# One mask product per score bank, over both diagonals, in the score products' rounded 32-bit type

## The chip, the cores and the metric

The kernel runs on one core of one Trainium2 chip. The metric is device microseconds of one execution; the median of three runs is compared. TensorE is called PE below, VectorE DVE, ScalarE ACT, GpSimd POOL, SyncE SP.

## The reference, cut to what matters

One layer of two blocks over x of 8 batches, 512 tokens and 256 features, each block inside `x = x + layernorm(block(layernorm(x)))`. The first block is a gated convolution. The second is attention with 16 heads of 16 features and then a mixture of four experts, computed densely. The change touches the attention scores:

```python
q = _rms(heads(wq), qn_w)
k = _rms(heads(wk), kn_w)
scores = jnp.einsum('bhqd,bhkd->bhqk', q, k) * HD ** (-0.5)
causal = jnp.tril(jnp.ones((T, T), bool))
scores = jnp.where(causal[None, None], scores, -jnp.inf)
attn = jax.nn.softmax(scores, axis=-1)
```

In the reference T is 512 here, so each head has 4 by 4 tiles of 128 tokens, of which the 4 on the diagonal are partly masked and 6 are masked whole and never computed.

## The kernel before

The program has two phases. Phase one does the mixer and the attention, phase two the experts; only phase one changes.

Phase one goes through the batches in turns. A turn has 40 slots, `PU = NPAIR * UNITS`: 8 pairs of heads by 5 units. In one turn the attention of batch `att` is worked on together with the mixer of batch `mix`, two batches ahead, the q, k and v products of `qkv`, one ahead, and the last steps (`tail`) of the batch behind. Each engine has its own queue and meets the same slots in the same order, which the tables `FRONT` and `ODD` and the functions named `turn` write out by hand. Six of the eight turns that hold attention also hold a mixer.

The scores of a pair are computed twice. `scores_for_max` computes them as queries by keys into one of two PSUM banks `mx_bank`, for a pair two ahead; DVE takes the row maxima (`maxima`, L773 and L769), negates them (`minus_max`, L780, L782), PE transposes them (`max_transposed`, L972), ACT moves them (L555) and sends them by DMA into two rows of `qS` (`max_rows`, L560). Then `scores` computes keys by queries with those rows, so that the maximum is subtracted, into one of two banks `st_bank`, and ACT takes the exponential (`exps`, L566). `values_summed` (L994) multiplies them by v.

A pair's 20 computed tiles fill five banks, one for each unit. Units 0 and 2 are one row of four tiles (512 columns). Units 1 and 3 are rows of three tiles and of one (384 and 128 columns). Unit 4 is the rows of two tiles of both heads (256 and 256). The masking is done by PE: behind each row's product stands a second product, identity by mask, that adds -1e30 to the masked half of the diagonal tile. `q` and `k` are stored as rounded 32-bit numbers (`F32R`), identity and masks as 16-bit (`ident16`, `mask_q`, `mask_k`).

A bank is free again when DVE (`mx_read`) or ACT (`exp_done`) has read it; PE waits for that ahead of the unit that writes it. The next pair's first unit of `scores` waits for its DMA (`rows`). SP sends q and k of a pair four ahead (`stack`, L359 and L360), once `st_full` says that the pair whose place it takes has been used.

Of the kernel before, what the change touches and what calls it, by code (L numbers as in the profile page):

```python
# [128 lines left out]
def mixer_attention_experts(nc, d, scratch, out):  # L129
# [21 lines left out]
    with ExitStack() as ctx:  # L151
# [8 lines left out]
        with ExitStack() as first:  # L160
# [4 lines left out]
            ident = sb("ident", [P, P])  # L165
            ident16 = sb("ident16", [P, P], BF16)
            mask_q = sb("mask_q", [P, P], BF16)
            mask_k = sb("mask_k", [P, P], BF16)
            minus_half = sb("minus_half", [P, NT])
# [107 lines left out]
            def units(descending):  # L277


                w = (lambda i: (i + 1) * P) if descending else (lambda j: (NT - j) * P)  # L280
                full, three, two, one = (3, 2, 1, 0) if descending else (0, 1, 2, 3)
                res = []
                for h in range(2):
                    res.append([(h, full, 0, w(full))])
                    res.append([(h, three, 0, w(three)), (h, one, w(three), w(one))])
                res.append([(0, two, 0, w(two)), (1, two, w(two), w(two))])
                return res
# [35 lines left out]
            with nc.Block() as block:  # L323
# [67 lines left out]
                def _(pool):  # L391
                    pool.dma_start(x[:], of_batch(x_dram, 0)).then_inc(x_loaded, 16)
                    nc.gpsimd.memset(ident[:], 0.0)
                    nc.gpsimd.memset(mask_q[:], 0.0)
                    nc.gpsimd.memset(mask_k[:], 0.0)
                    nc.gpsimd.memset(minus_half[:], -0.5)
# [4 lines left out]

                    nc.gpsimd.affine_select(out=mask_q[:], in_=mask_q[:], compare_op=ALU.is_ge, fill=MASKED,
                                            base=0, pattern=[[-1, P]], channel_multiplier=1)
                    nc.gpsimd.affine_select(out=mask_k[:], in_=mask_k[:], compare_op=ALU.is_ge, fill=MASKED,
                                            base=0, pattern=[[1, P]], channel_multiplier=-1).then_inc(pool_pre, 1)
                    pool.wait_ge(pool_pre, 2)
                    nc.gpsimd.tensor_copy(ident16[:], ident[:]).then_inc(consts, 1)
                    link, xlink, ulink = Links(pool, pool_mix, 7), Links(pool, pool_x, 6), Links(pool, pool_u, 1)
# [473 lines left out]
                def _(pe):  # L882
# [69 lines left out]
                    def qk_transposes(t, b, c):  # L952
# [3 lines left out]
                        fb.now_full(transposes(bank, [qk_raw[:, i, c * P:(c + 1) * P] for i in range(NT)]), f"qt{c}")  # L956

                    def scores_for_max(b, pair, n):
                        s, k = pair % SLOTS, pair * UNITS + n
                        if n == 0:  # L960
                            pe.wait_ge(stacked[s], b * (NPAIR // SLOTS * 32) + (pair // SLOTS + 1) * 32)
                        pe.wait_ge(mx_read, b * PU + k + 1)
                        t = mx_bank[k % 2]
                        for h, i, c, w in MAX_UNITS[n]:
                            mm(t[:, c:c + w], qS[0:SR, s, h, i * P:(i + 1) * P], kS[0:SR, s, h, 0:w], start=True, stop=False)  # L965
                            last = mm(t[:, c + i * P:c + w], ident16[:], mask_q[:], start=False, stop=True)  # L966
                        last.then_inc(mx_full, 1)

# [5 lines left out]
                    def scores(b, pair, n):  # L974
# [5 lines left out]
                        for h, j, c, w in ST_UNITS[n]:  # L980
                            mm(t[:, c:c + w], kS[0:SR + 2, s, h, j * P:(j + 1) * P], qS[0:SR + 2, s, h, j * P:T], start=True, stop=False)  # L981
                            last = mm(t[:, c:c + P], ident16[:], mask_k[:], start=False, stop=True)  # L982
                        last.then_inc(st_full, 1)

# [545 lines left out]
```

## Time and profile before

| | |
|---|---|
| median of 3 runs | 1615.5 us (1615.43, 1615.5, 1623.36) |
| the profiled execution's own time | 1624.05 us |
| its span, first to last instruction | 1622.4 us |
| mean granted TensorE clock in it | 0.920 of full speed |
| PE busy | 1412.0 us, 87% |
| DVE busy | 814.0 us, 50% |
| ACT busy | 637.7 us, 39% |
| turns with attention | 159.7 to 918.3 us after the start |
| experts' first product | 962.9 us after the start |

A busy PE in this profile is not PE at its peak: a matmul's time includes the way through the array, and the next begins before it ends. What one product costs in a row of products is the step from its start to the start of the next. The granted clock has two levels here, 2.4 GHz (1.0) and 1.2 GHz (0.5).

### The profile page before, as it was taken

Reading aid. Unit: us, or ns where it says so; the run is one execution under the profiler, and the core shown is the slowest. Engines: PE = TensorE matmul, PEld = TensorE weight load, DVE = VectorE, ACT = ScalarE, POOL = GpSimd, SP = SyncE. Lnnn points to the kernel's source line nnn. Section 1 sums busy time; section 2 is a strip of 40 time slices with the busy share of each in tenths; the row PEclk is TensorE's granted clock in tenths of the full one; section 3 lists DMA queues with packets and bytes.
Section 4 is the critical chain, followed back from the end, with each engine's and each line's share of the span. In section 5 each row is a group of like instructions: output and inputs, shape, how many; then the busy total and the mean of one; then the engine's idle time right before and its main releaser. Section 6 shows DMA issues by size and latency. Waiting matters only on the chain. (4 is left out here: it accounts for less than half of the span.)

```text
span 1622.4 us, 23129 instructions
## 1 busy us (share of the span) xinstructions
PE 1412.0 (87%) x8000; PEld 1098.9 (68%) x8000; DVE 814.0 (50%) x1974; ACT 637.7 (39%) x1108; POOL 260.0 (16%) x362
## 2 busy tenths in 40 slices
PE   5466989989898898989968639999999999999997
PEld 4244756667566675755645337979797979797986
DVE  5565857678676776766634224242423232323322
ACT  3041554546455463553534235151515151515140
POOL 4252315132241412413000000000000000000000
PEclk9676999999989999898988859999999999999999
DMA  2013122322323223232322051010101010101000
GB/s 80 14 41 103 66 89 83 118 77 81 107 78 109 85 70 105 81 107 68 111 63 84 9 204 37 1 40 1 39 0 39 0 39 0 39 0 39 5 10 13
DMA packets 47517, 94.67 MB, mean 58 GB/s; under 512 B 4304, under 2 KB 26064, under 8 KB 47056
## 3 DMA queue, kind: packets, MB, share of 16 engines
q1 hardware_dynamic: 42832, 80.61, 15.3%
q0 software_dynamic: 3456, 12.58, 2.6%
q8 instruction: 38, 0.62, 0.2%
q10 hardware_dynamic: 1152, 0.52, 0.1%
q14 instruction: 39, 0.32, 0.1%
HBM read 59.63 MB, written 33.55 MB: 57 GB/s over the span
## 5 line engine op out<-in xcount | busy, mean ns | idle before, releaser
L566 ACT ACTIVATE pt<-bank 128x512 f32<-128x512 f32 x320 | 190.3, 597 | 163.8 <-PE bank L982 159.1
L773 DVE TENSOR_REDUCE mxs<-bank 128x1 f32<-128x512 f32 (+2 forms) x384 | 183.2, 507 | 96.3 <-PE bank L966 89.9
L965 PE MATMUL bank<-kS,qS 96*128 96x512 f32 (+3 forms) x512 | 192.0, 419 | 33.4 <-DVE mxs L773 27.4
L981 PE MATMUL bank<-qS,kS 98*128 98x512 f32 (+3 forms) x512 | 183.1, 402 | 38.4 <-DMA qS<-nmT 37.8
L965 PEld LDWEIGHTS bank<-kS,qS 96*128 96x128 f32 x512 | 110.6, 216 | 41.5 <-DVE mxs L773 21.3
L981 PEld LDWEIGHTS bank<-qS,kS 98*128 98x128 f32 x512 | 105.4, 206 | 49.0 <-DMA qS<-nmT 39.0
L1249 ACT ACTIVATE exact<-bank 128x512 f32<-128x512 f32 x80 | 47.9, 599 | 202.6 <-PE bank L1448 199.5
L1347 DVE TENSOR_TENSOR h_l<-exact,h_h 128x512 fp32r<-128x512 f32 x80 | 55.1, 692 | 132.7 <-ACT h_h L1250 132.3
L966 PE MATMUL bank<-mask_q,ident 128*128 128x128 bf16 x512 | 119.0, 242 | 0.0
L982 PE MATMUL bank<-mask_k,ident 128*128 128x128 bf16 x512 | 116.9, 239 | 0.0
L1362 DVE SCALAR_TENSOR_TENSOR xr_sb<-bank,wts,xr_sb 128x192 f32<-128x192 f32 x128 | 47.5, 413 | 129.2 <-PE bank L1462 129.2
L1448 PE MATMUL bank<-h_h,e_l_l 128*128 128x512 f32 x256 | 101.4, 396 | 0.0
L1448 PE MATMUL bank<-h_h,e_l_h 128*128 128x512 f32 x256 | 101.1, 395 | 0.0
L1448 PE MATMUL bank<-h_l,e_l_h 128*128 128x512 f32 x256 | 100.8, 394 | 0.0
L994 PE MATMUL bank<-pt,v 128*32 128x512 f32 (+3 forms) x1024 | 91.8, 507 | 7.7 <-PEq L106 7.7
L1256 ACT ACTIVATE hidden<-bank 128x512 f32<-128x512 f32 x96 | 57.5, 599 | 103.6 <-PE bank L1448 103.6
L982 PEld LDWEIGHTS bank<-mask_k,ident 128*128 128x128 bf16 x512 | 51.6, 101 | 54.2 <-issue 40.0
L935 PE MATMUL bank<-wout,sz 128*128 128x256 f32 x256 | 70.9, 430 | 18.1 <-DVE sz L706 18.1
L1462 PE MATMUL bank<-e_down_sb,hidden 128*128 128x192 f32 x512 | 84.5, 326 | 0.0
L1462 PEld LDWEIGHTS bank<-e_down_sb,hidden 128*128 128x128 f32 x512 | 83.1, 190 | 0.1
L966 PEld LDWEIGHTS bank<-mask_q,ident 128*128 128x128 bf16 x512 | 52.5, 103 | 41.3 <-issue 14.0
L480 POOL TENSOR_TENSOR sz<-sz,xc 128x512 f32<-128x512 f32 x32 | 39.6, 1267 | 219.7 <-ACT xc L528 219.7
(220 smaller groups left out, 3022.8 us busy)
## 6 DMA issues: line engine op xcount, KB each, us to landing
qS<-q_dram SPq DMA_DIRECT2D x64, 256.0 KB
kS<-k_dram SPq DMA_DIRECT2D x64, 256.0 KB
x_sb<-in_x POOLq DMA_DIRECT2D x8, 512.0 KB, 7.4
x_dram<-u POOLq DMA_DIRECT2D x8, 512.0 KB, 3.5
xr_dram<-xc POOLq DMA_DIRECT2D x8, 512.0 KB, 4.5
q_dram<-zT_h SPq DMA_DIRECT2D x16, 256.0 KB
q_dram<-zT_l SPq DMA_DIRECT2D x16, 256.0 KB
k_dram<-sq SPq DMA_DIRECT2D x16, 256.0 KB, 2.7
```

Source lines behind the costliest of these rows:

```text
L566: activation(pt[:, k % PTS, :], st_bank[k % 2][:], ACT.Exp).then_inc(exp_done, 1)
L773: last = nc.vector.tensor_reduce(m[:, h * 4 + i:h * 4 + i + 1], t[:, c:c + w], AX.X, ALU.max)
L935: last = mm(bank[:, i * D:(i + 1) * D], sz[:, c, tok], wout[:, c, :], start=(c == 0), stop=(c == IC - 1))
L965: mm(t[:, c:c + w], qS[0:SR, s, h, i * P:(i + 1) * P], kS[0:SR, s, h, 0:w], start=True, stop=False)
L966: last = mm(t[:, c + i * P:c + w], ident16[:], mask_q[:], start=False, stop=True)
L981: mm(t[:, c:c + w], kS[0:SR + 2, s, h, j * P:(j + 1) * P], qS[0:SR + 2, s, h, j * P:T], start=True, stop=False)
L982: last = mm(t[:, c:c + P], ident16[:], mask_k[:], start=False, stop=True)
L994: last = mm(bank[32 * q:32 * (q + 1), j * P:T], v[:, j, h * CH + pair, :], pt[:, (pair * UNITS + n) % PTS, c:c + w], start=(j == 0), stop= ...
L1256: UB.now_moved(activation(hid[kind][:, m, :], t[:], ACT.Gelu), 2 + n)
L1347: tt(split_into[name][1][:, m, :], exact[:, k % 2, :], split_into[name][0][:, m, :].bitcast(F32), ALU.subtract).then_inc(lo_ready, 1)
L1448: last = mm(t[:], w, moving[source][v][:, c, :], start=(c == 0 and j == 0), stop=(c == chunks - 1 and j == 2))
L1462: last = mm(t[:, i * DO:(i + 1) * DO], hid[e][:, c, tok], w[:, c, :], start=(c == 0), stop=(c == HC - 1))
```

## The change

Identity and masks become rounded 32-bit. The mask product is issued once for a unit, behind all its score products, by `add_masks`: over 128 columns where the unit has one row, over both diagonal tiles where it has two. For this the order of the rows in units 1 and 3 of `scores` is turned, so that the two diagonals lie side by side; in unit 4 they lie 256 columns apart and the output is given as two blocks of 128, with the mask repeated. The second product of a unit no longer starts an accumulation of its own (`start=(c == 0)`).

```diff
-            ident16 = sb("ident16", [P, P], BF16)
-            mask_q = sb("mask_q", [P, P], BF16)
-            mask_k = sb("mask_k", [P, P], BF16)
+            ident_r = sb("ident_r", [P, P], F32R)
+            mask_q = sb("mask_q", [P, P], F32R)
+            mask_k = sb("mask_k", [P, P], F32R)
...
-                    res.append([(h, three, 0, w(three)), (h, one, w(three), w(one))])
+                    if descending:
+                        res.append([(h, three, 0, w(three)), (h, one, w(three), w(one))])
+                    else:
+                        res.append([(h, one, 0, w(one)), (h, three, w(one), w(three))])
...
-                    nc.gpsimd.tensor_copy(ident16[:], ident[:]).then_inc(consts, 1)
+                    nc.gpsimd.tensor_copy(ident_r[:], ident[:]).then_inc(consts, 1)
...
+                    def add_masks(t, unit, diagonal, mask):
+
+                        at = [diagonal(i, c, w) for _, i, c, w in unit]
+                        if len(at) == 1:
+                            return mm(t[:, at[0]:at[0] + P], ident_r[:], mask[:], start=False, stop=True)
+                        step = at[1] - at[0]
+                        first = at[0] if step == P else 0
+                        both = t[:, first:first + 2 * step].rearrange("p (u c) -> p u c", u=2)[:, :, at[0] - first:at[0] - first + P]
+                        return mm(both, ident_r[:], mask[:].unsqueeze(1).to_broadcast([P, 2, P]), start=False, stop=True)
...
                         for h, i, c, w in MAX_UNITS[n]:
-                            mm(t[:, c:c + w], qS[0:SR, s, h, i * P:(i + 1) * P], kS[0:SR, s, h, 0:w], start=True, stop=False)
-                            last = mm(t[:, c + i * P:c + w], ident16[:], mask_q[:], start=False, stop=True)
-                        last.then_inc(mx_full, 1)
+                            mm(t[:, c:c + w], qS[0:SR, s, h, i * P:(i + 1) * P], kS[0:SR, s, h, 0:w], start=(c == 0), stop=False)
+                        add_masks(t, MAX_UNITS[n], lambda i, c, w: c + w - P, mask_q).then_inc(mx_full, 1)
...
                         for h, j, c, w in ST_UNITS[n]:
-                            mm(t[:, c:c + w], kS[0:SR + 2, s, h, j * P:(j + 1) * P], qS[0:SR + 2, s, h, j * P:T], start=True, stop=False)
-                            last = mm(t[:, c:c + P], ident16[:], mask_k[:], start=False, stop=True)
-                        last.then_inc(st_full, 1)
+                            mm(t[:, c:c + w], kS[0:SR + 2, s, h, j * P:(j + 1) * P], qS[0:SR + 2, s, h, j * P:T], start=(c == 0), stop=False)
+                        add_masks(t, ST_UNITS[n], lambda j, c, w: c, mask_k).then_inc(st_full, 1)
```

PE's queue at slot 28 of a turn (unit 3 of a pair), before. The product behind `<-` that stands first is the one that streams, the second is the one whose weights are loaded; L981 is `scores`, L965 `scores_for_max`, L982 and L966 are their masks.

```order
L890 MATMUL bank<-wqkv_h,hT_l 128x256
L981 MATMUL bank<-qS,kS 128x384
L982 MATMUL bank<-mask_k,ident 128x128
L981 MATMUL bank<-qS,kS 128x128
L982 MATMUL bank<-mask_k,ident 128x128
L962 REGISTER_ALU
L965 MATMUL bank<-kS,qS 128x384
L966 MATMUL bank<-mask_q,ident 128x128
L965 MATMUL bank<-kS,qS 128x128
L966 MATMUL bank<-mask_q,ident 128x128
```

The same place in the changed kernel, where the lines are numbered anew (L993 and L978 the scores, L969 `add_masks` for two diagonals, L965 for one).

```order
L893 MATMUL bank<-wqkv_h,hT_l 128x256
L993 MATMUL bank<-qS,kS 128x128
L993 MATMUL bank<-qS,kS 128x384
L969 MATMUL bank<-mask_k,ident_r 128x256
L975 REGISTER_ALU
L978 MATMUL bank<-kS,qS 128x384
L978 MATMUL bank<-kS,qS 128x128
L969 MATMUL bank<-mask_q,ident_r 128x256
```

Four products of 128 columns became two of 256, and the narrow row of `scores` moved ahead of the wide one. The next place is slot 29 (unit 4), before and then in the changed kernel.

```order
L981 MATMUL bank<-qS,kS 128x256
L982 MATMUL bank<-mask_k,ident 128x128
L981 MATMUL bank<-qS,kS 128x256
L982 MATMUL bank<-mask_k,ident 128x128
L962 REGISTER_ALU
L965 MATMUL bank<-kS,qS 128x256
L966 MATMUL bank<-mask_q,ident 128x128
```

```order
L993 MATMUL bank<-qS,kS 128x256 x2
L969 MATMUL bank<-mask_k,ident_r 128x2x128
L975 REGISTER_ALU
L978 MATMUL bank<-kS,qS 128x256 x2
L969 MATMUL bank<-mask_q,ident_r 128x2x128
```

Here too each unit has one mask product fewer, with an output of two blocks of 128. In units 0 and 2 the order stays, and only the type of the mask product changes. The queues of DVE and ACT hold the same instructions in the same order as before, and nothing is issued by another queue.

## Rows read from the trace of the kernel before

**Rows 1.** The page, busy time and instructions of each engine.

```profile
PE 1412.0 (87%) x8000; PEld 1098.9 (68%) x8000; DVE 814.0 (50%) x1974; ACT 637.7 (39%) x1108; POOL 260.0 (16%) x362
```

**Rows 2.** Stretches: from:to length, busy of each engine, clock, DMA share, GB/s.

```profile
355.50:456.00 100.50, 90.87 (x601) 65.64 (x601) 71.69 (x174) 50.41 (x87) 29.91 (x42) 0.95 0.28 90
762.70:851.70 89.00, 69.50 (x507) 48.78 (x506) 46.87 (x114) 37.46 (x72) 1.42 (x4) 0.87 0.29 90
```

**Rows 3.** The same view, one turn (456.0 to 555.2) in seven stretches.

```profile
456.00:482.50 26.50, 26.50 (x168) 18.43 (x168) 18.96 (x38) 14.69 (x28) 16.42 (x20) 0.88 0.25 81
482.50:500.70 18.20, 17.49 (x119) 12.44 (x117) 17.30 (x37) 9.31 (x18) 0.00 (x0) 1.00 0.27 83
500.70:513.70 13.00, 11.36 (x67) 7.87 (x67) 7.68 (x17) 11.86 (x15) 4.96 (x4) 1.00 0.43 144
513.70:525.90 12.20, 10.49 (x50) 8.10 (x50) 5.59 (x13) 2.16 (x5) 0.00 (x0) 0.86 0.39 129
525.90:540.10 14.20, 14.05 (x116) 10.39 (x115) 10.12 (x31) 6.80 (x15) 1.27 (x2) 1.00 0.14 44
540.10:547.90 7.80, 5.28 (x51) 3.02 (x51) 6.05 (x19) 2.28 (x4) 3.29 (x7) 1.00 0.50 128
547.90:555.20 7.30, 5.67 (x37) 4.02 (x37) 6.17 (x21) 3.21 (x6) 2.15 (x5) 0.94 0.22 67
```

**Rows 4.** Waits from 159.7 to 950 us: total us, times, longest.

```profile
DVE mxs L773 <- PE bank L966: 89.7, 76, 7.5
DVE rc L790 <- DMA xr_dram<-otok: 53.3, 7, 11.6
...
PE bank L981 <- DMA qS<-nmT: 37.8, 15, 6.8
PE bank L965 <- DVE mxs L773: 22.7, 28, 3.9
```

**Rows 5.** Weight loads by line and shape: busy us, mean ns, idle before.

```profile
L965 PEld LDWEIGHTS bank<-kS,qS 96*128 96x128 f32 x512 | 110.6, 216 | 41.5 <-DVE mxs L773 21.3 <-issue 11.9 <-DVE mxs L769 3.7
...
L966 PEld LDWEIGHTS bank<-mask_q,ident 128*128 128x128 bf16 x512 | 52.5, 103 | 41.3 <-issue 14.0
```

**Rows 6.** PE's timeline, slots 27 to 29: start us, duration us, instruction.

```profile
632.80 0.40 PE L981 MATMUL bank<-qS,kS 98*128 98x512 f32 x1
633.04 0.23 PE L982 MATMUL bank<-mask_k,ident 128*128 128x128 bf16 x1
633.08 0.47 PE L965 MATMUL bank<-kS,qS 96*128 96x512 f32 x1
633.39 0.23 PE L966 MATMUL bank<-mask_q,ident 128*128 128x128 bf16 x1
...
634.11 0.29 PE L890 MATMUL bank<-wqkv_h,hT_l 128*128 128x256 f32 x1
634.23 0.34 PE L981 MATMUL bank<-qS,kS 98*128 98x384 f32 x1
634.41 0.23 PE L982 MATMUL bank<-mask_k,ident 128*128 128x128 bf16 x1
634.45 0.30 PE L981 MATMUL bank<-qS,kS 98*128 98x128 f32 x1
634.60 0.23 PE L982 MATMUL bank<-mask_k,ident 128*128 128x128 bf16 x1
...
636.48 0.36 PE L981 MATMUL bank<-qS,kS 98*128 98x256 f32 x1
636.68 0.23 PE L982 MATMUL bank<-mask_k,ident 128*128 128x128 bf16 x1
```

**Rows 7.** PE's timeline, four-column products of the experts' gate, two per row.

```profile
1052.26 0.36 PE L1429 MATMUL bank<-gate_w_sb,xf_h 128*128 128x4 f32 x2
1052.48 0.36 PE L1429 MATMUL bank<-gate_w_sb,xf_l 128*128 128x4 f32 x2
```

**Rows 8.** PE's timeline, eight plain 32-bit products of 256 columns (L935).

```profile
620.34 1.95 PE L935 MATMUL bank<-wout,sz 128*128 128x256 f32 x8
```

**Rows 9.** PE's timeline, the v group in slot 0 of two turns.

```profile
356.33 2.36 PE L994 MATMUL bank<-pt,v 128*32 128x512 f32 x32
...
457.46 4.50 PE L994 MATMUL bank<-pt,v 128*32 128x512 f32 x32
```

More of the change, by code:

```diff
@@ L393, in _ @@
                     nc.gpsimd.memset(ident[:], 0.0)
-                    nc.gpsimd.memset(mask_q[:], 0.0)
-                    nc.gpsimd.memset(mask_k[:], 0.0)
+                    nc.gpsimd.memset(mask_q[:].bitcast(F32), 0.0)
+                    nc.gpsimd.memset(mask_k[:].bitcast(F32), 0.0)
                     nc.gpsimd.memset(minus_half[:], -0.5)
@@ L400, in _ @@
                                             base=0, pattern=[[-1, P]], channel_multiplier=1)
-                    nc.gpsimd.affine_select(out=mask_q[:], in_=mask_q[:], compare_op=ALU.is_ge, fill=MASKED,
+                    nc.gpsimd.affine_select(out=mask_q[:], in_=mask_q[:].bitcast(F32), compare_op=ALU.is_ge, fill=MASKED,
                                             base=0, pattern=[[-1, P]], channel_multiplier=1)
-                    nc.gpsimd.affine_select(out=mask_k[:], in_=mask_k[:], compare_op=ALU.is_ge, fill=MASKED,
+                    nc.gpsimd.affine_select(out=mask_k[:], in_=mask_k[:].bitcast(F32), compare_op=ALU.is_ge, fill=MASKED,
                                             base=0, pattern=[[1, P]], channel_multiplier=-1).then_inc(pool_pre, 1)
                     pool.wait_ge(pool_pre, 2)
-                    nc.gpsimd.tensor_copy(ident16[:], ident[:]).then_inc(consts, 1)
+                    nc.gpsimd.tensor_copy(ident_r[:], ident[:]).then_inc(consts, 1)
                     link, xlink, ulink = Links(pool, pool_mix, 7), Links(pool, pool_x, 6), Links(pool, pool_u, 1)
```

## The prediction

> **What bounds the kernel now.** I read the busy line first. PE is busy 87% of the span, DVE 50% [rows 1]. The experts, from 962.9 us on, hold no mask product, so the change can only act in the eight attention turns, some 760 us long. In a typical one PE is busy 90.9 of 100.5 us and DVE 71.7 [rows 2]. Neither share says what a faster PE would bring, so I cut one turn at the places where the limit passes from one engine to another [rows 3]; the reader should compare in each row the length with PE's and DVE's busy time.
>
> Slots 0 to 9 (26.5 us): PE is busy throughout, DVE 19 us. PE sets the pace. Slots 10 to 15 (18.2 us): DVE is busy 17.3 us, with the convolution, the normalization of q and k and the maxima, so DVE sets the pace and PE would only wait longer for a free bank. Slots 16 to 21 (13 us): ACT is busy 11.9 us with the two silus. Slots 22 to 25 (12.2 us): PE runs the output projection, but DVE ends this stretch on a DMA, the store of the residual rows that must be done before `otok` is written again; such waits add up to 53.3 us in seven turns [rows 4]. Slots 26 to 31 (14.2 us): PE is busy 14.05, DVE 10.1; PE sets the pace. Slots 32 to 34 (7.8 us): PE is busy 5.3 us and then waits for the rows of maxima that come by DMA into `qS`. In slots 35 to 39 (7.3 us) PE sets the pace for the two slots that lead to the next such DMA, and the DMA covers the rest. In all turns PE waits 37.8 us for that DMA and 22.7 us for DVE's maxima, while DVE waits 89.7 us for masked banks [rows 4]. So PE is the limit in about half of a turn.
>
> **What the change does on PE.** I take steps from start to start at full clock [rows 6]. A rounded product behind a product of its own type takes its columns and little more: 0.12 us for 256 columns (634.11 to 634.23), 0.18 for 384, 0.24 for 512. A 16-bit mask product is followed by the next one after 0.04 us, but that next product takes 0.20 for 256 columns and 0.31 for 512: 0.07 to 0.08 us more than in a row of its own type. I read this as a weight load that stands bare after the change of type. So a mask product costs 0.04 + 0.08 = 0.12 us now.
>
> A pair has 8 mask products on each side (`scores` and `scores_for_max`), 0.96 us. Afterwards it has 5, two of 128 and three of 256 columns. A rounded product of 256 columns is 0.12 us, from the row above. A rounded one of 128 columns in a row of its type does not occur before. From below, its columns alone are half of 256's, 0.06; from above, 0.12. The nearest row is the gate's four-column products with 32-bit weights, two in 0.22 us [rows 7], 0.11 each, which is what a 32-bit weight load leaves room for however few the columns. I take 0.11. The new masks then cost 2 x 0.11 + 3 x 0.12 = 0.58 us. The score product of 128 columns now takes 0.15 with a bare load (634.45 to 634.60), so 0.07 without it; in a row it meets the same 0.11, two times 0.04 more. The sum afterwards is 0.66, the saving 0.30 us for a side and 0.60 for a pair: 0.02 in each of units 0 and 2, 0.16 in units 1 and 3, 0.24 in unit 4. Over 64 pairs PE has 38 us less to do, 4.8 us a turn. At the lower clock the same v group takes 4.50 us in place of 2.36 [rows 9], so steps, and the saving, are about twice as long there. With 0.12 in place of 0.11 it is 0.26 a side, with 0.06 it is 0.48.
>
> The mask load itself gets longer. A 16-bit one takes 103 ns, a 32-bit one of the scores 216 [rows 5]. The steps of 0.12 us above already hold such loads hidden behind the product before, so I add nothing; the rival below takes the cover away. The Trainium skill speaks against this part of the change (TensorE: Matmul & The Clock Gate, section on weight-path perf modes): a fast weight load is used for 128 weights of any type but FP32. The trace agrees that the 16-bit load is the short one, 103 against 216 ns. By that rule, 640 long loads replace 1024 short ones, which with the durations of the rows is 138 us of loads in place of 105: 33 us more on PE if no load were hidden. By the steps, which hold load and product, PE has 38 us less.
>
> The turned rows of `scores` change where ACT's result lies and not how much is read. The memsets, selects and the cast on POOL are of the same sizes and stand at the start, long before PE's first transposes. Nothing is moved past SP or POOL. No wait is added; a unit's bank is announced by its last product as before, only earlier.
>
> **What of it reaches the end.** By stretches of the turn. Slots 0 to 9 hold two pairs' units, 1.20 us; DVE has slack there until the last unit, where little is left, so 1.1. Slots 10 to 15 are DVE's: 0. In 16 to 21 one `scores_for_max` of unit 1 stands on the way to ACT: 0.08. In 22 to 25 the saving ends at the residual store: 0, at most 0.4. In 26 to 31 stand units 1, 2, 3, 4, 0 and 1, 0.76. In 32 to 34 the DMA covers it: 0. In 35 and 36 stand units 0 and 1, 0.18, and the DMA covers the rest. That is 2.1 us a turn, 44% of the 4.8. The last two turns have no mixer and a lighter PE, 69.5 of 89.0 us busy in the first [rows 2], with less DVE work and more waiting for DMA; I take the same 2.1 for each. Eight turns give 17 us. The profiled execution, 1624.05 us with a span of 1622.4, should come to 1607; it lies 8.5 us above the median, so for the median 1615.5 I expect 1599.
>
> **Rivals.** More of it arrives (14%). If DVE's waits and the DMAs start earlier with PE and nothing else binds, the end gains all 38 us, 1577. For it: DVE still waits 89.7 us for masked banks, and every DMA that PE waits for is itself released by PE's work. Against it: 17.3 of 18.2 us busy on DVE, and ACT's silus.
>
> Nothing measurable (19%), 1608 to 1623. The new product could run at the plain 32-bit rate: eight plain products of 256 columns take 1.95 us, 0.22 a step [rows 8]. Then the masks cost 3 x 0.22 + 2 x 0.11 = 0.88, with the 0.08 as much as now, and the time stays 1615.5. Against it: all operands are of the rounded type, and the score products do not show that rate. Or the clock takes it back: the 2.7 us a turn that don't arrive become idle time of PE in front of the turn's end. One turn began at half clock after such waits, and its v group took 4.50 us against 2.36 [rows 9]. With as much again in the scores around it that is 4 us a turn; four further turns would give back 16.
>
> Slower (7%): the identity's long load stands bare. If the load of `ident_r` can't run beside the score product ahead of it, each of the 5 mask products pays 0.19 more (the load of about 0.2 us [rows 5], less what the step holds): 0.95 a side against 0.30 saved. That is 0.65 x 128 = 83 us on PE, of which 44% arrive, 36 us: 1652. It decides from 0.06 us of bare load a product. Against it: the rounded products of 256 columns at 0.12, and 0.11 with four columns, hide such loads every time. For it: the mask as streaming operand is repeated and the output is in two blocks, which no row shows.
>
> **How the numbers follow.** The forecast (gain of 9 to 28 us, 1588 to 1607) has 60%, more 14%, nothing 19%, slower 7%. A measurement of this kernel tells 0.5%, 8 us, from no change; the three runs before are 8 us apart. The forecast and the first rival lie on the faster side of that, 74%, which I round to 75%; same 18%, slower 7%. The range leaves out the slower rival and most of the largest gains: from 33 us saved to 4 us saved, 1582 to 1612.
>
> **What would show it.** Right: 640 mask products in place of 1024, steps of 0.12 for 256 columns and 0.11 for 128, no bare load behind them; the first stretch of a turn about 1 us shorter, the second of the same length with DVE busy nearly throughout; more PE waiting for DVE's maxima and for the DMA into `qS` than 22.7 and 37.8 us. Wrong: a step over 0.18 for a mask product or for the product behind it; the same DVE waits at slots 0 to 9; more of the half clock at the turns' starts; or a turn shorter by the full 4.8 us, which would say that I have taken DVE and the DMAs for tighter than they are.

## The result and the profile after

The changed kernel takes 1609.3 us in the median of 19 runs, the kernel before 1619.1 us in as many beside it: ratio 0.9945, 95% interval 0.9926 to 0.9965. In a second comparison it was 0.9952 (0.9929 to 0.9975). So it is 8 to 10 us faster. The direction was forecast; the 17 us were not reached. 1609 lies inside the range, but also inside the 1608 to 1623 of the rival "nothing measurable", so the number alone decides nothing.

The profiled execution took 1607.8 us with a span of 1606.2. Its busy line, which answers to [rows 1]:

```profile
PE 1382.2 (86%) x7616; PEld 1130.0 (70%) x7616; DVE 812.7 (51%) x1974; ACT 634.6 (40%) x1108; POOL 261.4 (16%) x362
```

384 products and 384 loads fewer, and PE busy 30 us less. The products of the masks and their loads, in groups by line and shape (L969 two diagonals, L965 one; busy us, mean ns, idle before):

```profile
L969 PE MATMUL bank<-mask_q,ident_r 128*128 128x256 f32 x192 | 63.5, 331 | 0.0
L969 PE MATMUL bank<-mask_k,ident_r 128*128 128x256 f32 x192 | 55.4, 288 | 0.0
...
L969 PEld LDWEIGHTS bank<-mask_q,ident_r 128*128 128x128 f32 x192 | 38.6, 201 | 0.0
...
L965 PE MATMUL bank<-mask_k,ident_r 128*128 128x128 f32 x128 | 29.6, 231 | 0.0
```

The loads take 201 ns where the 16-bit ones took 103 [rows 5], as expected. Whether they are hidden, the steps must say. PE's timeline, slots 26 to 28 of the fourth of the eight turns, answers to [rows 6]:

```profile
529.40 0.28 PE L969 MATMUL bank<-mask_k,ident_r 128*128 128x256 f32 x1
529.52 0.40 PE L978 MATMUL bank<-kS,qS 96*128 96x384 f32 x2
529.75 0.33 PE L969 MATMUL bank<-mask_q,ident_r 128*128 128x256 f32 x1
...
530.74 0.40 PE L993 MATMUL bank<-qS,kS 98*128 98x512 f32 x1
530.98 0.22 PE L965 MATMUL bank<-mask_k,ident_r 128*128 128x128 f32 x1
531.04 0.45 PE L978 MATMUL bank<-kS,qS 96*128 96x512 f32 x1
531.33 0.22 PE L965 MATMUL bank<-mask_q,ident_r 128*128 128x128 f32 x1
531.39 0.34 PE L893 MATMUL bank<-wqkv_h,hT_h 128*128 128x256 f32 x1
```

The reader should take differences of the starts. A mask of 256 columns: 529.40 to 529.52, 0.12 us, and the 384 and 128 columns behind it take 0.23, with nothing bare. A mask of 128 columns: 530.98 to 531.04, only 0.06, but the 512 columns behind it take 0.29 in place of 0.24. Together 0.11, the figure of the forecast, though composed otherwise.

The same turn in seven stretches, which answers to [rows 3]. (From:to, length, then busy us and instructions of PE, PEld, DVE, ACT, POOL, the granted clock, DMA share, GB/s. The cuts are the starts of slots 0, 10, 16, 22, 25, 32, 35. Those of [rows 3] lie up to 1.7 us off these starts, and its fifth stretch begins with slot 25, not 26, so lengths are compared below from exact starts.)

```profile
452.85:480.29 27.44, 27.44 (x162) 21.59 (x163) 20.07 (x42) 15.76 (x30) 16.89 (x21) 0.88 0.20 68
480.29:495.85 15.56, 14.67 (x101) 11.44 (x99) 14.78 (x33) 7.19 (x13) 0.00 (x0) 1.00 0.29 95
495.85:509.98 14.13, 11.52 (x65) 8.75 (x64) 8.80 (x19) 12.78 (x16) 4.98 (x4) 1.00 0.40 135
509.98:519.85 9.87, 8.15 (x45) 7.04 (x46) 4.37 (x8) 2.09 (x5) 0.00 (x0) 1.00 0.42 140
519.85:537.09 17.24, 14.88 (x108) 11.69 (x107) 10.25 (x33) 6.02 (x13) 1.27 (x2) 0.90 0.12 43
537.09:545.60 8.51, 7.04 (x51) 3.52 (x49) 7.13 (x22) 2.34 (x5) 2.79 (x7) 0.80 0.45 120
545.60:552.54 6.94, 5.29 (x35) 4.46 (x32) 5.81 (x20) 3.69 (x7) 2.42 (x4) 0.93 0.22 68
```

The limits stand where they stood: PE busy throughout in the first stretch, DVE 14.8 of 15.6 us in the second, ACT 12.8 of 14.1 in the third. New is the clock in the sixth, 0.80 where [rows 3] has 1.00 for its like. (The cuts of [rows 3] also make the prediction's slots too long or too short: from exact starts the kernel before has 15.4 us in slots 10 to 15, not 18.2, and 8.8 in slots 26 to 31, not 14.2. Which engine sets the pace in them comes out the same.) The waits of the attention turns (us in total, times, longest), which answer to [rows 4]:

```profile
DVE rc L793 <- DMA xr_dram<-otok: 54.7, 7, 11.8
...
DVE mxs L776 <- PE bank L965: 47.1, 36, 6.0
PE bank L978 <- DVE mxs L776: 44.2, 48, 8.6
...
DVE mxs L776 <- PE bank L969: 30.9, 30, 5.1
...
PE bank L993 <- DMA qS<-nmT: 29.4, 15, 4.4
```

DVE waits 78 us for masked banks where it waited 89.7, and PE waits 44.2 us for DVE's maxima where it waited 22.7.

One turn of one trace isn't enough for a difference of 1 us. Slot 0 alone takes 2.9 to 7.1 us from turn to turn. So I take all traces whose mixer turns have the old mask products (before, e2, e14) and all whose mixer turns have merged ones (after, e1, e3, e13), and average the six turns with a mixer. Lengths run from the start of a slot's first `scores` product to the start of a later slot's; the mean of each trace stands in brackets.

| slots | not merged, us | merged, us | difference | forecast |
|---|---|---|---|---|
| 0 | 4.80 (5.42, 4.09, 4.90) | 5.37 (5.64, 5.08, 5.29, 5.49) | +0.57 | with the next row |
| 1 to 9 | 21.66 | 20.52 | -1.14 | -1.1 |
| 10 to 15 | 15.39 | 15.63 | +0.24 | 0 |
| 16 to 21 | 14.62 | 14.47 | -0.15 | -0.08 |
| 22 to 25 | 17.50 | 17.47 | -0.03 | 0 |
| 26 to 34 | 18.11 | 17.33 | -0.78 | -0.76 |
| 35 to 39 | 7.69 | 7.81 | +0.12 | -0.18 |
| turn | 99.77 (100.49, 99.53, 99.28) | 98.59 (98.40, 98.96, 98.67, 98.33) | -1.18 | -2.1 |
| each of the last two turns | 78.13 (78.01, 79.34, 77.03) | 78.23 (75.89, 78.87, 79.35, 78.81) | +0.10 | -2.1 |

(In the last row e13 is with those not merged and e14 with the merged ones, since each merges one part of the batches only.) Slots 10 to 18 together are 21.17 us not merged and 21.19 merged, so the +0.24 and most of the -0.15 in the third and fourth row are one limit that PE doesn't move. Six times 1.18 is 7.1 us, beside the 8 to 10 measured. The shortfall against the forecast is 0.9 us in each of six turns, mostly slot 0, and 2.1 in each of the last two.

### The profile page after: what moved, and what is told of

Read it like the earlier page. It is cut to its first block and busy times, and to the rows that moved or that the text cites. A ratio compares the mean times of both kernels' runs of the same rounds, so it can differ in the third digit from the quotient of the medians.

```text
span 1606.2 us, 22361 instructions
## 1 busy us (share of the span) xinstructions
PE 1382.2 (86%) x7616; PEld 1130.0 (70%) x7616; DVE 812.7 (51%) x1974; ACT 634.6 (40%) x1108; POOL 261.4 (16%) x362
## 5 line engine op out<-in xcount | busy, mean ns | idle before, releaser
L978 PE MATMUL bank<-kS,qS 96*128 96x512 f32 (+3 forms) x512 | 148.8, 353 | 52.4 <-DVE mxs L776 47.5
L993 PE MATMUL bank<-qS,kS 98*128 98x512 f32 (+3 forms) x512 | 161.7, 378 | 30.1 <-DMA qS<-nmT 29.4
L978 PEld LDWEIGHTS bank<-kS,qS 96*128 96x128 f32 x512 | 89.1, 203 | 74.7 <-DVE mxs L776 46.1
L993 PEld LDWEIGHTS bank<-qS,kS 98*128 98x128 f32 x512 | 92.3, 200 | 47.5 <-DMA qS<-nmT 31.4
L1005 PE MATMUL bank<-pt,v 128*32 128x512 f32 (+3 forms) x1024 | 95.1, 522 | 7.8 <-PEq L106 7.8
L1005 PEld LDWEIGHTS bank<-pt,v 128*32 128x32 f32 x1024 | 34.1, 126 | 65.7 <-issue 59.3
L938 PEld LDWEIGHTS bank<-wout,sz 128*128 128x128 f32 x256 | 54.5, 221 | 33.0 <-DVE sz L709 15.7
L1312 DVE SCALAR_TENSOR_TENSOR xf_l<-bank,n_w_sb,xf_h 128x512 fp32r<-128x512 f32 x16 | 11.4, 747 | 121.3 <-ACT xf_h L1250 121.3
L698 DVE SCALAR_TENSOR_TENSOR xc<-xi,vecs,xc 128x512 f32<-128x512 f32 x96 | 69.5, 764 | 0.5
```

Of the source, the lines that this page charges most:

```text
L698: last = stt(xc[:, m, :], xi[:, m, j:j + T], w, xc[:, m, :], ALU.mult, ALU.add)
L938: last = mm(bank[:, i * D:(i + 1) * D], sz[:, c, tok], wout[:, c, :], start=(c == 0), stop=(c == IC - 1))
L1005: last = mm(bank[32 * q:32 * (q + 1), j * P:T], v[:, j, h * CH + pair, :], pt[:, (pair * UNITS + n) % PTS, c:c + w], start=(j == 0), stop= ...
```

## The experiments

**e1, the changed kernel again,** for a second comparison and a second trace.

> The changed kernel once more, beside the others on one chip. Theory A (other engines and DMAs hold the rest): PE's saving of 0.6 us a pair is there, but only what is saved in slots 0 to 9 of a turn, 1.0 us, reaches the end, and what is saved in slots 26 to 31 is waited away at DVE in slots 32 and 33; 8 to 10 us faster than before, ratio about 0.994. Theory B (the clock takes it back): the whole 2.1 us a turn arrives, 17 us, and more of the half clock gives 7 us back; the turns of its trace then show more time at half clock than the 121 us of before.

1617.6 us beside 1625.5 (0.9952). Its trace has a span of 1622.6 us at clock 0.919, 16 us more than the first trace of the same kernel: single executions lie that far apart, which is why a table over several traces is needed. Half clock covers 114.9 us of its attention turns and 114.6 in the first trace, beside 121 before and 104 in e2: the sum over all turns, which the second theory wanted to see grow, doesn't tell the kernels apart.

**e2, the type alone.** Rounded identity and masks, one product for each row of tiles, rows in the old order. (The diff is against the kernel before.)

```diff
-                            last = mm(t[:, c + i * P:c + w], ident16[:], mask_q[:], start=False, stop=True)
+                            last = mm(t[:, c + i * P:c + w], ident_r[:], mask_q[:], start=False, stop=True)
```

> One part alone: identity and masks in the rounded type, still one mask product per row of tiles (8 a pair and side, of 128 columns). By steps, a rounded product of 128 columns costs 0.06 itself and delays the one behind it by 0.05, together 0.11, against 0.12 of the 16-bit one, and the narrow score product costs 0.04 more: 0.96 against 0.96 us a side. Both theories: no change, ratio 0.998 to 1.002. If the type alone were the gain, it would be 0.995.

1628.7 us, 1.0015 (0.9992 to 1.0038): nothing. PE's timeline, unit 4 of `scores`:

```profile
628.90 0.22 PE L992 MATMUL bank<-mask_k,ident_r 128*128 128x128 f32 x1
628.96 0.33 PE L991 MATMUL bank<-qS,kS 98*128 98x256 f32 x1
629.13 0.23 PE L992 MATMUL bank<-mask_k,ident_r 128*128 128x128 f32 x1
```

The mask takes 0.06 and the 256 columns behind it 0.17, 0.23 in all; in 16 bits it was 0.04 and 0.20 [rows 6]. Whatever the long loads cost is within these 0.23, and the type alone gains nothing.

**e3, the merge alone,** with 16-bit identity and masks.

```diff
-            ident_r = sb("ident_r", [P, P], F32R)
+            ident_r = sb("ident_r", [P, P], BF16)
```

> The other part alone: one mask product per bank, but identity and masks in 16 bits. The product of 256 columns should cost 0.04 + 0.05 + 0.08 = 0.17 us, so five masks 2 x 0.12 + 3 x 0.17 = 0.75, and the narrow score product, now in front of or behind its own type, 0.08 more: 0.83 against 0.96 us a side, 0.26 a pair. Theory A: under half of that arrives, 3 to 7 us faster, ratio 0.996 to 0.998, about half the gain of the whole change. Theory B: the same saving with less idle time, 5 to 9 us.

1614.2 us, 0.9937 (0.9915 to 0.9959), no less than the full change and 10 us below the kernel before, where I had expected 3 to 7. PE's timeline:

```profile
534.89 0.28 PE L969 MATMUL bank<-mask_k,ident_r 128*128 128x256 bf16 x1
534.93 0.48 PE L978 MATMUL bank<-kS,qS 96*128 96x384 f32 x2
535.25 0.28 PE L969 MATMUL bank<-mask_q,ident_r 128*128 128x256 bf16 x1
```

A 16-bit mask of 256 columns again steps in 0.04, and the 384 and 128 columns behind it take 0.32 in place of 0.23: 0.13 with its 256 columns, where the 128 of [rows 6] cost 0.12. So a 16-bit mask costs the change of type, hardly its columns; two diagonals for the price of one. All of the gain is in merging. The Trainium skill (TensorE: Matmul & The Clock Gate, weight-path perf modes) names the fast load for non-FP32 weights; the loads are the short ones here (101 to 105 ns), but e2 and e3 show that their length decided nothing.

**e4, no masks at all.** The mask products are left out, and so is the masking of the scores.

```diff
-                        add_masks(t, MAX_UNITS[n], lambda i, c, w: c + w - P, mask_q).then_inc(mx_full, 1)
+                        last.then_inc(mx_full, 1)
```

> Leaves out the masking: no mask product at all, so that PE has 0.96 - 0.08 = 0.88 us a side less than before, 14 us a turn, three times what the change saves. Theory A: DVE's and ACT's work and the DMAs bound the turn; slots 0 to 9 can give 3 us, the others 0 to 1, so 20 to 32 us faster than before (ratio 0.980 to 0.988), far from the 113 us that PE has less to do; DVE busy nearly throughout in slots 10 to 15 and 26 to 33. Theory B: PE has 10 us a turn more to wait, the half clock covers much more of the attention (over 180 us), and the gain is under 15 us. If PE's saving arrived in full: 0.93.

1596.9 us, 0.9823 (0.9792 to 0.9855). Before, masks cost PE 0.12 x 16 x 64 = 123 us at full clock, of which the narrow score products, now in a row, take 10 back; of the 113 us that PE has less to do 29 arrive, 26%. Its span has a clock of 0.899, and half clock covers 176 us of the attention turns, half as much again as in the others. Slots 10 to 15 and 32 to 34 of the fourth turn, in the columns of the stretches above:

```profile
475.40:492.37 16.97, 14.99 (x89) 10.64 (x87) 16.20 (x35) 6.55 (x13) 0.00 (x0) 0.90 0.29 93
...
530.77:540.44 9.67, 7.21 (x43) 3.13 (x43) 7.60 (x23) 2.02 (x4) 3.48 (x7) 0.71 0.45 115
```

Both are longer than with the masks (15.56 and 8.51 us), at a lower clock, though PE has less to do. PE's timeline shows what precedes the lower clock in the first:

```profile
485.66 0.50 PE L978 MATMUL bank<-kS,qS 96*128 96x256 f32 x2 [1.91 <-DVE mxs L776]
```

PE has caught up with DVE and stands for 1.9 us. But the clock is not what makes slots 10 to 15 longer: they take 17.06 and 17.09 us in the first two turns, wholly at full clock, and 16.7 to 17.1 in the four others with 3.4 us of half clock each. DVE is busy 16.2 of the 17.0 us; slots 1 to 9 are 2 us shorter than in the changed kernel, and some of DVE's work from there now lies in this stretch. Whether the clock lengthens slots 32 to 34 this run doesn't tell.

**e5 and e6, a lighter DVE** on both kernels. Three of its operations work on a part of their elements: the convolution's taps and the gate on 128 of 512 columns, the addition of x on 64 of 256. The result of the convolution block is thereby incomplete.

```diff
-                                last = stt(xc[:, m, :], xi[:, m, j:j + T], w, xc[:, m, :], ALU.mult, ALU.add)
+                                last = stt(xc[:, m, 0:P], xi[:, m, j:j + P], w, xc[:, m, 0:P], ALU.mult, ALU.add)
```

> The kernel before with DVE's load cut: leaves out part of the convolution's taps, of the gating and of the residual add (128 of 512 columns, or 64 of 256, are worked on), some 9 us of DVE's 72 in a turn; PE's work is untouched. It is the base for the next kernel. Theory A: DVE holds slots 10 to 15, so this alone gains 3 to 5 us a turn, 20 to 35 us, ratio 0.978 to 0.988. Theory B (clock): less.

> The changed kernel with the same cut of DVE's load (the same columns left out). Theory A: with DVE out of the way more of PE's saving arrives than the 9 us of the whole kernels: slots 10 to 19 shrink by 0.4 to 0.9 us against the light kernel before, where the full kernels had 21.38 in both, and slots 32 and 33 no longer give 0.5 us back; 13 to 22 us under the light kernel before. Theory B: DVE is not what holds it, the difference stays 9 us or less.

The lighter kernel before took 1627.1 us, 0.9994 (0.9962 to 1.0026). DVE was busy 55 us less and nothing came of it: I had expected 20 to 35 us, and missed. The stretch where DVE set the pace did get shorter (slots 10 to 18: 21.2 to 19.6 us), but slots 22 to 25 grew by as much (17.5 to 19.3), waiting for the store that ends them. The lighter changed kernel took 1603.8, 0.9856 (0.9814 to 0.9898): with DVE light the change is worth 1 - 0.9856/0.9994 = 1.4%, 22 us, in place of 0.5%. By the steps PE's saving is 38 us in both, and 22 of it arrive in place of 8 to 10. How much of that is DVE's doing is less clear. The light kernels' traces, one each, differ by 3.0 us a turn: 0.7 in slots 10 to 18, where the full kernels differ by nothing; 1.4 in slots 22 to 25, which the store ends; and 1.2 in slot 0, whose half clock fell from 3.6 to 1.1 us. Slots 32 and 33 still lose 0.5 (2.4 to 2.9 us), though I had expected that to go. So DVE is shown to hold PE's saving back in slots 10 to 18, about 4 us in six turns; the rest isn't shown to be DVE's.

**e7, the store first.** In the changed kernel SP issues the store of the residual rows ahead of those of q and k.

```diff
                         for p in range(NPAIR):
+                            if p == 3 and tail is not None:
+                                store_xr(t, tail)
...
-                            if p == 3 and tail is not None:
-                                store_xr(t, tail)
```

> The changed kernel, with SP sending the residual rows' store ahead of the q and k stores instead of behind them. In slots 22 to 26 DVE waits for this store (17.5 us for the stretch, with or without the masks' cost). Theory A: the stretch shrinks by 0.5 to 2 us a turn, to about 16, and the kernel is 4 to 12 us faster than the changed one, ratio to before 0.987 to 0.992. If the DMA was not what held it: as the changed one, 0.995.

1611.4 us, 0.989 (0.9844 to 0.9935). SP's issues of this one instruction in e7 and then in the changed kernel:

```profile
497.76 0.40 SPq L375 DMA_DIRECT2D xr_dram<-otok  x1
```

```profile
511.89 0.40 SPq L375 DMA_DIRECT2D xr_dram<-otok  x1
```

It is issued 14.1 us earlier, 12.3 of them not explained by the turn's earlier start; DVE's wait for it is gone from the list, and slots 22 to 25 take 16.1 us in place of 17.5.

**e8, the additions on POOL.** `add_x1`, 1.4 us a turn, goes from DVE to POOL in the changed kernel.

```diff
-                            if slot in (X1 + 1, X1 + 2):
-                                add_x1(mix, slot - X1 - 1)
...
+                            pool.wait_ge(x1_z, b + 1)
+                            alone(pool, passed)
+                            for i in range(2):
+                                last = tt(u[:, 2 * i:2 * i + 2, :], x[:, 2 * i:2 * i + 2, :], z[:, 2 * i:2 * i + 2, :], ALU.add)
```

> The changed kernel, with the two residual adds of slots 30 and 31 on POOL instead of DVE (1.4 us of DVE's work, 2.6 us on POOL). Theory A: slots 32 and 33, where the changed kernel gave 0.5 us a turn back (3.31 against 2.81), fall to 2.3 or less, and 2 to 6 us are gained on the changed kernel if the DMA of the maxima does not take them, ratio 0.991 to 0.995. If DVE was not what held these slots, they stay at 3.3; POOL's adds could also come late for the statistics in slot 32, then the stretch grows.

1614.3 us, 0.9927 (0.9892 to 0.9962), not told apart from the change alone. Slots 32 and 33 fell from 3.31 to 2.61 us, but slot 34 grew from 5.6 to 7.1: it ends with the DMA of the rows in nearly all turns. In the unmerged traces before and e2 that DMA is issued 9.4 to 9.6 us after the start of slot 26, in after, e1 and e8 at 8.7 to 8.8, and slot 35 starts 7.5 to 10.1 us later in all of them; over the seven traces of the table it is 8.6 us later in the mean without the merge and 8.5 with it. That is the 0.7 us that the change gains between 26 and 34. Making DVE faster there brought nothing.

**e9 and e10, filling PE's wait for the DMA,** on the kernel before and on the changed one. PE computes products that are overwritten at once: 8 ahead of pair 7, 4 ahead of pair 0.

```diff
+                            for _ in range({0: 4, 7: 8}.get(pair, 0)):
+                                mm(t[:], kS[0:SR, s, 0, 0:P], qS[0:SR, s, 0, :], start=True, stop=True)
+                            pe.wait_ge(rows[pair % 2], b * (NPAIR * 8) + (pair // 2 + 1) * 16)
```

> The kernel before, with idle time of PE filled: ahead of the first scores product of pair 7 stand 8 products of 512 columns, of pair 0 four, written into the free bank and overwritten; PE would otherwise stand waiting there for the rows that come by DMA (in the traces of the kernel before 1.2 to 3.6 us ahead of slot 35, 0.3 to 1.6 us ahead of slot 0). Eight take 1.9 us at full clock, four 1.0. Theory A (the half clock behind such waits costs time): half clock in slot 0 falls from 3.9 us a turn to under 2, slot 0 from 5.4 to about 4.4 us, and the time falls by 3 to 8 us against the kernel before. Theory B (the clock costs nothing that counts): no change, or up to 5 us slower where the products last longer than the wait.

> The same 8 and 4 products in the changed kernel. Theory A (the clock took back part of the change's gain, in slots 34 to 0): the ratio to the warm kernel before is clearly lower than the changed kernel's to the kernel before, 0.991 or less in place of 0.995 (15 us or more of gain in place of 9). Theory B (what PE saved is lost to DVE's maxima and the last two turns whatever the clock does): the difference between the two warm kernels is 7 to 11 us, as between the plain ones.

1633.5 (1.0048, 1.0015 to 1.0082) and 1621.3 us (0.9966, 0.9929 to 1.0002). The fill costs 8 us on the kernel before and some 3 on the changed one: eight products last longer than some of the waits, and slot 34 of e9 has only 0.4 and 0.8 us of idle time left in the third and fourth turn. In slots 35 to 39 the half clock fell from 4.6 to 1.7 us a turn, but slot 0 kept its 3.9. So that wait is not what slows slot 0. The two kernels are 12 us apart (ratio 0.992), which with intervals of 0.3% each way tells neither theory from the other.

**e11 and e12, combinations** with the store first: the additions on POOL, and the fill of e10.

> The changed kernel with both side changes: the residual rows' store ahead of q and k in SP's queue, and x plus convolution block added on POOL in place of DVE. If the stretches are separate (22 to 25 bound by the store, 32 to 33 by DVE), the gains against the changed kernel add, about 7 and 2 us: 0.983 to 0.987 of the kernel before. If the adds' gain ends at the rows' DMA in slot 34, as it did alone, 0.988 to 0.990, the same as the store alone.

> The changed kernel with the store first and the 8 and 4 filling products. Theory A: 3 to 8 us less than the store alone, 0.984 to 0.987 of the kernel before. Theory B: 0.989 or more.

1609.5 us (0.9906, 0.9877 to 0.9934) and 1617.9 us (0.9966, 0.9935 to 0.9996). The additions give nothing beside the store, as alone; the fill takes back 8 us of what the store gives beside e11, and 12 beside e7's ratio.

**e13 and e14, where the gain arises.** The merged products for the first six batches only, and for the last two only; the other batches have one mask product for each row.

```diff
+                    def merged(b):
+                        return not (isinstance(b, int) and b >= B - 2)
```

> The changed kernel with the merged mask products only for the first six batches; the last two batches (turns without a mixer) have one mask product per row again, in the rounded type. Forecast's sum: six turns by 2.1 us = 12.6 us less than before, ratio 0.992. Theory now (mixer turns gain 1.3 us each in the traces, the last two next to nothing): about 8 us less, 0.995, the same as with all eight.

> The other part alone: merged mask products only for the last two batches. Forecast's sum: 4.2 us less than before, 0.9975. Theory now: 0 to 2 us, 0.999 or more. Rival (the last two turns are the ones that gain): 8 us, 0.995.

1618.3 us, 0.9953 (0.9924 to 0.9982), 7.6 us less than before; and 1623.2 us, 1.0000 (0.9976 to 1.0023). By e14's interval the last two turns give at most 4 us, and nothing by its median.

The traces show where PE's saving goes in the first of these two turns. PE's and DVE's long waits there in the kernel before, and then in the changed one:

```profile
819.10 0.79 PE L981 MATMUL bank<-qS,kS 98*128 98x512 f32 x1 [6.78 <-DMA qS<-nmT]
822.34 0.26 DVE L790 RECIPROCAL rc<-bank 128x16 f32<-128x16 f32 x1 [11.64 <-DMA xr_dram<-otok]
823.93 0.76 PE L965 MATMUL bank<-kS,qS 96*128 96x512 f32 x1 [3.90 <-DVE mxs L773]
```

```profile
799.29 0.50 PE L993 MATMUL bank<-qS,kS 98*128 98x512 f32 x1 [3.00 <-DMA qS<-nmT]
806.81 0.26 DVE L793 RECIPROCAL rc<-bank 128x16 f32<-128x16 f32 x1 [11.76 <-DMA xr_dram<-otok]
808.40 0.77 PE L978 MATMUL bank<-kS,qS 96*128 96x512 f32 x1 [8.55 <-DVE mxs L776]
```

DVE (`rc` is its first step towards `otok`) stands for the store of the residual rows, 11.1 to 12.1 us in this turn of all seven traces, merged or not, and PE stands for DVE. The merge only moves PE's idle time: without it PE waits 6.5 to 7.2 us for the rows and then 3.5 to 3.9 for DVE, with it up to 3.2 us for the rows and 7.8 to 10.2 for DVE, 10 to 12 us together either way. The store alone is not what holds this turn: in e7, where it is issued first and DVE's wait is gone, PE waits 10.7 us at the same place for the DMA that brings the next batch's k (`kS<-k_dram`), and the turn is no shorter (90.9 us, beside 87.5 to 89.9 in the merged traces). So this stretch belongs to the DMAs that SP issues together there. In both turns together half clock covers 19.9 us of each when not merged (17.1 to 22.2 in single traces) and 24.3 when merged (20.5 to 27.2). These 4.4 us more can cost PE 2.2 us of work a turn at most; whether they cost the time anything is not shown, nor where the last turn's saving goes.

**e15 and e16, filling PE's waits for DVE's maxima,** on the changed kernel and on the one before: products into the free `scores` bank ahead of the waits in slots 32 and 39 (4 and 5, and 2 and 5).

```diff
+                        if pair == 0 and n == 2 and has_previous(b):
+                            fill(b * PU - 6, st_bank[1], s, 4)
+                        if pair == 1 and n == 4 and has_previous(b):
+                            fill(b * PU + 1, st_bank[0], s, 5)
                         pe.wait_ge(mx_read, b * PU + k + 1)
```

> The changed kernel with the two waits for DVE's maxima filled: 4 products of 512 columns into the free bank ahead of the wait of 1.05 us in slot 32, 5 ahead of the wait of 1.39 us in slot 39. Theory A (these waits put slots 34 and 0 at half clock, and that takes gain back): half clock in slots 34 and 0 falls from 1.9 + 4.3 us a turn to under 2 in sum, slot 0 from 5.3 to about 4.1 us, and the time is 5 to 10 us less than the changed kernel's, 0.989 to 0.992 of the kernel before. Theory B (the half clock there comes whatever PE does in these waits, or costs nothing that counts): 0.995, or up to 3 us slower.

> The kernel before with the same fill, 2 products ahead of its wait of 0.52 us in slot 32 and 5 ahead of its wait of 1.23 us in slot 39. Theory A: slot 0's half clock of 3.9 us a turn falls as well, 4 to 7 us less than the kernel before; if the change made it worse, the gain here is smaller than with the changed kernel. Theory B: 1.000 to 1.002.

1607.8 us, 0.9917 (0.9886 to 0.9948), some 5 us below the changed kernel's ratio, but the two intervals overlap; and 1621.6 us, 0.9995 (0.9966 to 1.0023). PE's timeline of the changed kernel at the turn's end, and then that of e15:

```profile
551.66 0.80 PE L978 MATMUL bank<-kS,qS 96*128 96x256 f32 x2 [1.39 <-DVE mxs L776]
552.25 0.42 PE L969 MATMUL bank<-mask_q,ident_r 128*128 128x256 f32 x1
552.54 0.79 PE L993 MATMUL bank<-qS,kS 98*128 98x512 f32 x1
553.13 0.31 PE L965 MATMUL bank<-mask_k,ident_r 128*128 128x128 f32 x1
```

```profile
550.00 1.31 PE L977 MATMUL bank<-qS,kS 96*128 96x512 f32 x5
551.55 0.50 PE L990 MATMUL bank<-kS,qS 96*128 96x256 f32 x2 [0.24 <-DVE mxs L776]
...
553.78 0.49 PE L1005 MATMUL bank<-qS,kS 98*128 98x512 f32 x1 [1.61 <-DMA qS<-nmT]
554.11 0.22 PE L965 MATMUL bank<-mask_k,ident_r 128*128 128x128 f32 x1
```

Behind the wait of 1.39 us the 512 columns step in 0.59 (552.54 to 553.13) and the turn begins at half clock. With the wait filled they step in 0.33, at a granted clock of 1.00. They follow a wait of 1.61 us for the DMA, though, and 0.7 us behind their start the clock fell to half for 3.4 us of the same slot. As means over the turns: half clock in slot 34 falls from 1.9 us a turn (merged; 0.6 when not merged) to 0.1, in slot 0 from 3.8 (2.6 when not merged) to 2.2, and slot 0 takes 4.6 us in place of 5.4. Slots 35 to 39 take 8.4 us in place of 7.8, so the turn is 0.5 us shorter in all.

**e17, the fill beside the store.**

> The changed kernel with the two waits for maxima filled (4 and 5 products, slots 32 and 39) and the residual rows' store ahead of q and k. The store alone gave 0.989 of the kernel before, the fill alone 0.9917, the change alone 0.995. If the two act in different stretches (22 to 25 and slot 0), 0.984 to 0.988, some 20 to 26 us less than the kernel before. If both shorten waits ahead of the same DMA, 0.989 to 0.992, no better than one of them.

1603.8 us, 0.9894 (0.986 to 0.9929): the lowest median of a kernel that computes the whole, but the ratio is that of the store alone. Slot 0 of the fourth and of the fifth turn, and then slot 0 and slot 34 of the changed kernel:

```profile
452.08:456.06 3.98, 3.98 (x45) 2.39 (x45) 2.83 (x7) 1.31 (x3) 3.68 (x5) 1.00 0.26 89
547.82:551.78 3.96, 3.96 (x45) 2.37 (x45) 3.01 (x8) 1.30 (x3) 3.53 (x6) 1.00 0.33 94
```

```profile
452.85:459.90 7.05, 7.05 (x44) 3.59 (x45) 3.23 (x8) 1.34 (x3) 6.89 (x8) 0.53 0.10 38
540.45:545.60 5.15, 4.98 (x40) 2.03 (x39) 3.90 (x15) 0.60 (x1) 2.79 (x7) 0.67 0.64 164
```

Slot 0 takes 4 us at full clock and 7 at 0.53; its mean over the six turns is 3.8 us in e17 and 4.8 in e7. But slots 35 to 39 have 3.9 us of half clock where e7 has 2.4, and slots 19 to 21 take 9.6 us where e7 has 9.2. The intervals of both ratios are 0.35 to 0.45% wide each way, so 1 us a turn more or less would not show in the whole.

## Why the prediction was right in direction and twice too large

**What bounds the kernel: right.** The stretches that PE was to set gained (slots 1 to 9, 26 to 31), the one that DVE was to set did not (10 to 15, +0.24), ACT's gained 0.15, which only makes up for part of that, and the store's nothing. e6 confirms for slots 10 to 18 that DVE holds PE's saving back, and e7 that the store ends slots 22 to 25.

**PE's own saving: right.** 0.12 us for 256 columns and 0.11 for 128 in effect, no bare load, 640 products. The plain 32-bit rate and the bare identity load, the mechanisms of two rivals, are both refuted by the steps. The reading of the 16-bit mask (0.04 and 0.08 of bare load) was right too, and it held the lesson that e3 shows: since the columns cost nothing, merging in 16 bits does as well.

**What of it reaches the end: 2.1 us a turn, and this step failed,** at two of its terms.

First, "I take the same 2.1 for each" of the last two turns. They were counted with 4.2 us, and give 0 (e14: 1.0000; traces: +0.10 us a turn). The prediction had PE busy 69.5 of 89.0 us in front of it [rows 2], so PE was the limit less often there than in the others, and it had no cut of those turns into stretches to base a share on. What the traces show in its place, in the first of the two, is a stretch held by SP's DMAs: DVE waits 11 to 12 us for the residual store and PE for DVE, whatever the masks cost, and PE's wait for DVE's maxima grows from 3.9 to 8.6 us. The prediction named "more waiting for DMA" there and gave it no price; why the very last turn gains nothing stays open. These are 4.2 of the 9.7 us that are missing in the traces' sum (16.8 forecast, 7.1 in the table).

Second, the seam of the turns: 0.18 was counted in slots 35 and 36 and nothing taken back in slot 0. In the traces slots 35 to 39 lose 0.12 and slot 0 loses 0.57, 0.9 us a turn together against the forecast, 5 us in six turns. The prediction named the mechanism, "the clock takes it back", as part of the rival with 19%, and priced it at 4 us for a turn and at all or nothing. What the runs show is a smaller version in many turns. The faster PE meets DVE in slots 32 and 39. In slot 32 it stands for 0.8 to 1.1 us in place of 0.4 to 0.5, in every turn. In slot 39 the wait comes or doesn't: 1.2 us in 6 of 18 turns when not merged, 1.4 us in 15 of 24 when merged. Of the 21 turns that follow such a wait behind another mixer turn, 20 have half clock in slot 0; of the 13 that follow a turn without it, 2 have. (One turn with a wait of 0.34 us is left out.) The wait for the DMA ahead of slot 0 is longer in the same turns, but in e9, e10 and e12, where that one is filled and the one in slot 39 is not, slot 0 keeps 3.8 us of half clock behind it. Over all 19 traces slot 0 lasts 3.65 us and 0.44 for each us of half clock, to within 0.2. So the half clock in slots 34 and 0 grows by 1.2 and 1.2 us a turn, while that in 35 to 39 shrinks by 2.1, and over the whole turn it is 11.5 us in place of 10.9: it moves more than it grows. With these waits filled, slot 34's half clock goes, slot 0 takes 4.6 and 3.8 us in e15 and e17, and e15 is 0.3% below the change alone, within its interval. The same fill before gives nothing (e16), and beside the store it adds nothing to the whole (e17). The place and the mechanism are shown by the traces; how much of the total it cost is not settled between 0 and 5 us. Slot 0 also varies from trace to trace without any change (4.1 to 5.4 us when not merged), so its 0.57 alone is within that scatter.

**Slots 26 to 34: right in sum, for another reason.** I counted 0.76 for 26 to 31 and said that the DMA covers 32 to 34. In fact 26 to 31 gain 0.71, slots 32 and 33 lose 0.5 of it to DVE's maxima (3.3 us in place of 2.8), and slot 34 gives it back, because in most turns it ends with a DMA that is issued 0.7 us earlier. Hence 0.78, and hence e8's failure to gain there.

Of the signs named ahead, one of being wrong came, more of the half clock at the turns' starts (slot 0: 3.8 us in place of 2.6). Most of those of being right held: 1.1 us less in slots 1 to 9 (0.6 with slot 0), DVE busy nearly throughout in the second stretch, PE's waits for maxima up from 22.7 to 44.2 us. The wait for the DMA did not grow in the first trace (29.4 from 37.8 us) and was 39.2 in the second.

## What to carry to other kernels

Add up a saving by turns of different kinds, each cut into its own stretches, and take no share over from one kind to another. Look for the longest waits of the engines that yours waits for (here DVE's 11.6 us for a store): a saving ahead of such a wait can be waited away. Where two engines are nearly balanced, ask where the faster one will now stand for about a microsecond and what clock it resumes at. The short 16-bit product between rounded 32-bit ones paid for the change of type and hardly for its columns (0.12 us for 128, 0.13 for 256), so merge such products before changing their type; and of differences of 1 us a turn, judge only over several traces.

## What of the hardware was not expected

A rounded product of 128 columns steps in 0.06 us, as its columns say, but the one behind it then takes 0.05 us more (512 columns: 0.29, not 0.24). A 16-bit product of 256 columns, with output in two blocks and the mask repeated, steps in the same 0.04 us as one of 128, and what follows pays. The mask as a repeated operand cost nothing extra in either type.

The granted clock fell to the lower of its two levels, 1.2 GHz (0.5), after PE's waits of 1 to 2 us for DVE, in a stretch of PE's own full work: 0.53 in slot 0, which took 7.05 us where e17 has 3.98 at 1.00. Without any masks (e4) it also fell in slots 10 to 15, where it had been full with them, for 3.4 us in four of six turns, and that stretch was no longer for it: 16.7 to 17.1 us with it, 17.1 without.
